# Five slab buffers instead of four for the adjacency loads of layer 0

## What was changed

A fifth slab buffer is added, the last quarter of `nat[:, 1]`. Slab n lies in buffer n % 5, with a semaphore of its own per buffer. At the start five loads are issued instead of four, and the load that follows the transposes of slab m is that of slab m + 5 instead of m + 4.

```diff
+        slabs = [nat[:, 0, k] for k in range(SB)] + [nat[:, 1, 3]]
+        NSLAB = len(slabs)
-        N16 = [nat[:, 0, k].rearrange("p (q j) -> p q j", j=NB) for k in range(SB)]
+        N16 = [m.rearrange("p (q j) -> p q j", j=NB) for m in slabs]
...
-            def adj_load(s, k):
-                pool.dma_start(nat[:, 0, k, :], adj_v[s * SB + k]).then_inc(Z[f"adj{k}"], 16)
+            def adj_load(n):
+                pool.dma_start(slabs[n % NSLAB], adj_v[n]).then_inc(Z[f"adj{n % NSLAB}"], 16)
...
-            for k in range(1, SB):
-                adj_load(0, k)
+            for n in range(1, NSLAB):
+                adj_load(n)
 
             def binarise0(s, k):
-
-                pool.wait_ge(Z[f"adj{k}"], 16 * (s + 1))
-                nc.gpsimd.tensor_scalar(N8[k], N16[k], MASK, 0.0, ALU.min, ALU.max).then_inc(Z["binned"], 1)
+                n = SB * s + k
+
+                pool.wait_ge(Z[f"adj{n % NSLAB}"], 16 * (n // NSLAB + 1))
+                nc.gpsimd.tensor_scalar(N8[n % NSLAB], N16[n % NSLAB], MASK, 0.0, ALU.min, ALU.max).then_inc(Z["binned"], 1)
 
             def next_load(s, k):
 
-                pool.wait_ge(Z["turned"], 2 * (SB * s + k + 1))
-                adj_load(s + 1, k)
+                n = SB * s + k + NSLAB
+                if n < NB:
+                    pool.wait_ge(Z["turned"], 2 * (n - NSLAB + 1))
+                    adj_load(n)
...
-                        mm = nc.tensor.transpose(rowp[m][:, P * t:P * t + P], NW[k][:, SB * m + t, :], identf[:, :])
+                        mm = nc.tensor.transpose(rowp[m][:, P * t:P * t + P], NW[(SB * s + k) % NSLAB][:, SB * m + t, :], identf[:, :])
```

More of the change, by code:

```diff
@@ L194, in build @@
         IND = nat[:, 1, 2, 2048:2048 + NB * KS].rearrange("p (b k) -> p b k", k=KS)
-        N16 = [nat[:, 0, k].rearrange("p (q j) -> p q j", j=NB) for k in range(SB)]
-        N8 = [nat[:, 0, k].bitcast(U8).rearrange("p (q j) -> p q j", j=2 * NB)[:, :, 0:NB] for k in range(SB)]
-        NW = [nat[:, 0, k].bitcast(F32).rearrange("p (q t) -> p t q", t=2 * NT) for k in range(SB)]
+        slabs = [nat[:, 0, k] for k in range(SB)] + [nat[:, 1, 3]]
+        NSLAB = len(slabs)
+        N16 = [m.rearrange("p (q j) -> p q j", j=NB) for m in slabs]
+        N8 = [m.bitcast(U8).rearrange("p (q j) -> p q j", j=2 * NB)[:, :, 0:NB] for m in slabs]
+        NW = [m.bitcast(F32).rearrange("p (q t) -> p t q", t=2 * NT) for m in slabs]
         M = [stg[:, m].rearrange("p b i -> p (b i)") for m in range(2)]
@@ L251, in build @@
             "bins", "folded", "levels", "x_ok", "e_full", "t_used", "num_ok", "nat_mm", "agg_ok",
-            "y_full", "stored0", "stored1", "adj0", "adj1", "adj2", "adj3", "left", "go", "x_again")}
+            "y_full", "stored0", "stored1", "adj0", "adj1", "adj2", "adj3", "adj4", "left", "go", "x_again")}
         C = {n: sem(n) for n in (
@@ L424, in _ @@
         def _(pool):
-            def adj_load(s, k):
-                pool.dma_start(nat[:, 0, k, :], adj_v[s * SB + k]).then_inc(Z[f"adj{k}"], 16)
+            def adj_load(n):
+                pool.dma_start(slabs[n % NSLAB], adj_v[n]).then_inc(Z[f"adj{n % NSLAB}"], 16)
             nc.gpsimd.memset(VD[:, :, :], 0.0).then_inc(Z["zeroed"], 1)
             pool.wait_ge(loaded0, 32)
-            adj_load(0, 0)
+            adj_load(0)
             pool.wait_ge(entities_loaded, 16)
-            for k in range(1, SB):
-                adj_load(0, k)
+            for n in range(1, NSLAB):
+                adj_load(n)
             def binarise0(s, k):
-                pool.wait_ge(Z[f"adj{k}"], 16 * (s + 1))
-                nc.gpsimd.tensor_scalar(N8[k], N16[k], MASK, 0.0, ALU.min, ALU.max).then_inc(Z["binned"], 1)
+                n = SB * s + k
+                pool.wait_ge(Z[f"adj{n % NSLAB}"], 16 * (n // NSLAB + 1))
+                nc.gpsimd.tensor_scalar(N8[n % NSLAB], N16[n % NSLAB], MASK, 0.0, ALU.min, ALU.max).then_inc(Z["binned"], 1)
             def next_load(s, k):
-                pool.wait_ge(Z["turned"], 2 * (SB * s + k + 1))
-                adj_load(s + 1, k)
+                n = SB * s + k + NSLAB
+                if n < NB:
+                    pool.wait_ge(Z["turned"], 2 * (n - NSLAB + 1))
+                    adj_load(n)
             def general(l):
```

## The program it belongs to

```python
Wh, We = x @ W, entity_embs @ W
scores = (Wh @ a1)[:, None] + (We @ a2)[None, :]
e = where(scores > 0, scores, 0.2 * scores)
e = where(adj > 0, e, -9e15)
h = elu(softmax(e, axis=1) @ entity_embs + x)
x = layernorm(x + h)
# layers 1 to 3: the same shape of work on x itself, with the same adj
```

## The kernel as it stood

| quantity | value |
|---|---|
| median of 3 runs | 758.54 us (757.28 to 759.46) |
| the profiled execution | 760.86 us |
| its span in the trace | 759.2 us |
| TensorE busy | 654.1 us (86%) |
| VectorE busy | 612.8 us (81%) |
| GpSimd busy | 515.2 us (68%) |
| ScalarE busy | 391.8 us (52%) |
| software DMA queue (q0) | 33.56 MB, 22.6% of 16 engines' span |

### Profiler output for the unedited kernel

The page is one execution under the profiler, slowest core; times in us unless marked ns, Lnnn a source line. Parts: engine busy times, 40 slices in busy tenths (PEclk is TensorE's granted clock), DMA queues, the critical chain, the costliest instruction groups (busy, mean ns, idle before and its releaser), DMA issues.

```text
span 759.2 us, 9524 instructions
## 1 busy us (share of the span) xinstructions
PE 654.1 (86%) x3485; PEld 237.0 (31%) x3485; DVE 612.8 (81%) x660; ACT 391.8 (52%) x953; POOL 515.2 (68%) x189
## 2 busy tenths in 40 slices
PE   2768898999999888996899989889998897999991
PEld 1523243332333332322233322322332242233330
DVE  6867475585757689968999998899999879999976
ACT  2476697998979776752521544153144514414400
POOL 2228646444625530069699998989999997999930
PEclk9988899999999998998899999999999999999995
DMA  8996979958779502072254245234434433543311
GB/s 212 193 236 130 260 202 258 241 115 235 136 197 173 161 17 95 2 277 74 98 216 161 73 155 173 106 111 171 169 113 159 166 111 112 178 155 111 112 28 31
DMA packets 27014, 112.46 MB, mean 148 GB/s; under 512 B 7376, under 2 KB 7376, under 8 KB 15568
## 3 DMA queue, kind: packets, MB, share of 16 engines
q1 hardware_dynamic: 21840, 78.21, 28.8%
q0 software_dynamic: 4608, 33.56, 22.6%
q10 hardware_dynamic: 512, 0.02, 0.0%
HBM read 127.44 MB, written 17.89 MB: 191 GB/s over the span
## 4 chain that ended last, share of the span: by engine, by line
DVE 35%; PE 19%; issue 8%; DVEq 7%; ACT 4%; POOLq 1%; POOL 1%; ACTq 0%
DVE nat L1652 22%; PE accp L594 12%; DVE ring L1934 4%; PE Wall L839 3%; PE Wall L842 1%; ACT ring L1154 1%; DVE tmp L1475 1%; DVEq L1477 1%; ACT stg L1166 1%; ACT nat L994 1%; DVE agg L1438 1%; DVEq L1554 1%; PE Rall L619 1%; DVE Rall L1462 1%; DVE fst L1485 1%
## 5 line engine op out<-in xcount | busy, mean ns | idle before, releaser
L1652 DVE SCALAR_TENSOR_TENSOR nat<-Wall,qcol,stg 128x2048 f32<-128x2048 f32 (+1 forms) x145 | 306.7, 2169 | 9.8 <-issue 5.6
L594 PE MATMUL accp<-nat 128*64 128x512 f32 x1064 | 252.0, 610 | 32.6 <-DVE nat L1652 30.8
L536 POOL TENSOR_TENSOR ring<-ring,stg 128x2048 f32<-128x2048 f32 x59 | 269.2, 4570 | 0.0
L1934 DVE SCALAR_TENSOR_TENSOR ring<-accp,ccol,stg 128x512 f32<-128x512 f32 x256 | 172.7, 744 | 59.4 <-PE Wall L842 57.1
L1154 ACT ACTIVATE ring<-ring,ycol 128x512 f32<-128x512 f32 x256 | 166.0, 725 | 38.3 <-DVE ring L1934 37.8
L528 POOL TENSOR_SCALAR ring<-drow,qcol 128x2048 f32<-128x2048 f32 x59 | 116.7, 1981 | 72.6 <-DMA drow<-rowD 57.0
L594 PEld LDWEIGHTS accp<-nat 128*64 128x64 f32 x1064 | 74.2, 138 | 190.4 <-issue 128.1
L839 PE MATMUL Wall<-ring,nat 128*64 128x512 f32 x448 | 121.5, 668 | 8.2 <-ACT ring L1154 8.2
L594 PE MATMUL accp<-ring,nat 128*64 128x512 f32 x472 | 114.3, 606 | 0.0
L439 POOL TENSOR_SCALAR nat<-nat 128x4096 uint8<-128x4096 bf16 x28 | 100.7, 3608 | 0.8 <-issue 0.2
L426 POOL DMA_DIRECT2D nat<-in_adj_dram x32 | 20.2, 634 | 99.5 <-PE Rall L791 93.9
(11 more groups left out here) (207 smaller groups left out, 455.2 us busy)
## 6 DMA issues: line engine op xcount, KB each, us to landing
stg<-maskT SPq DMA_DIRECT2D x48, 1024.0 KB, 4.8
nat<-in_adj_dram POOLq DMA_DIRECT2D x32, 1024.0 KB, 11.1
maskT<-stg SPq DMA_DIRECT2D x8, 2048.0 KB, 15.2
drow<-rowD SPq DMA_DIRECT2D x6, 1024.0 KB, 4.7
drow<-rowD SPq DMA_DIRECT2D x1, 1536.0 KB, 11.8
ring<-n_L_gnn_entity_embs_dram SPq DMA_DIRECT2D x1, 1024.0 KB, 5.3
ring<-in_x_dram SPq DMA_DIRECT2D x1, 1024.0 KB, 11.4
out_dram<-h SPq DMA_DIRECT2D x2, 512.0 KB, 3.8
```

The lines of the kernel that those rows point to most:

```text
L536: nc.gpsimd.tensor_tensor(TP[:, q % TR, :], TP[:, q % TR, :], mtile[n % MR][:, :, b % SB], ALU.mult).then_inc(C["ptiles"], 1)
L594: mm = nc.tensor.matmul(accp[c // 2][a:a + F, :], values[:, b, :], t[:, CW * c:CW * c + CW], start=(b == 0), stop=(b == NB - 1))
L1652: e = v.scalar_tensor_tensor(out=T[:, d % TR, i], in0=Wall[:, i], scalar=qcol[:, par, b:b + 1], in1=mtile[n % MR][:, i, b % SB], op0=ALU.m ...
L1934: v.scalar_tensor_tensor(out=exps[:, n % 4, k, :], in0=accp[0][:, :], scalar=ccol[:, b:b + 1], in1=M8[s % 2][:, t, :, k], op0=ALU.max, op1 ...
```

## Expected

The prediction took layer 0 to be bounded by TensorE, with full DMA rings but no steady waits for slabs. Its sum was 758.5 - 0 = 758.5 us; it predicted 758.4 us, range 756.4 to 760.6.

## On the chip

New time over old: 0.9905, so faster.

| | before | after |
|---|---|---|
| median of 6 runs | 758.71 us (757.14 to 761.15) | 750.64 us (749.27 to 753.87) |
| ratio | | 0.9905, 95% interval 0.9881 to 0.9930 |
| the profiled execution, its span | 760.86, 759.2 us | 750.21, 748.4 us |
| TensorE busy | 654.1 us | 648.1 us |

The account below looks back on a forecast made before the run.

Parts of the forecast that it names:

- That TensorE bounds layer 0 and that no binarisation waits for a slab: Layer 0, steady part: TensorE busy 174.08 of 190 us; 28 GpSimd binarisations idle 0.8 us before them, none put to a DMA.
- what is removed from the path: 0 us: Whole kernel: the fifth buffer takes no waiting off the path, so 0 us is subtracted from 758.5 us.
- a gain would need a wait that the trace does not show: Possible faster outcome, for instance through less contention late in the layer; chance 0.13 of faster by over 0.3%.
- A load still follows the transposes of the same slab, and only its number is one higher: GpSimd's load issues in layer 0: their 93.9 us wait for TensorE's transposes to free a buffer stays as it is.
- The start: First slabs: VectorE's waits of 1.37 and 0.74 us stay; the second group of four had landed when touched at 56.67 us.
- The rival: Start: fifth load, asked for at about 9 us, shares full rings with slabs two to four; 763.8 us; chance of slower 0.12.

## Review

### Why the prediction was wrong

The prediction was 758.4 us, no change, and the time was 750.64 us.

**That TensorE bounds layer 0 and that no binarisation waits for a slab** were read rightly: TensorE was busy 174 of 190 us before and 177 after, and the 28 binarisations on GpSimd waited 0.8 us in all in both kernels.

**The step that failed is "what is removed from the path: 0 us".** It looked for waits on slabs only in front of the instructions that read slabs. The wait sat in the division near the end of the layer, which reads none: GpSimd issues the last load, multiplies, and drains, and the drain holds until GpSimd's own loads have landed. Before the change that was a wait of 12.4 us, put down to "issue" in the table of GpSimd's waits:

```profile
POOL agg L496 <- issue: 12.4, 1, 12.4
```

The last four binarisations, the transposes on TensorE (2.59 us idle, then eight products in 3.56 instead of 1.94 us at 1.2 GHz) and the end of the layer hung on it. The prediction says that a gain would need a wait that the trace does not show; the trace did show it, as this row and as the largest link of the chain of waits there (12.39 us), but without naming the load.

**Main cause.** With five buffers one slab fewer is left to ask for in the last super-block, three instead of four. The rings delivered four in 25.3 us and three in 19.8 us from the first issue, so the last slab landed 5.5 us sooner against the rest of the layer, the drain came free 1.5 us after it, and TensorE no longer waited. The last stretch of the layer (between the last two guards of rows on VectorE) fell from 42.02 to 36.21 us; the idle time and the slower products named above are 4.2 of these 5.8 us. Three changes show it: with semaphores in place of the division's drains, four buffers alone reached 750.94 us; with the last four loads put back to their old places, five buffers took 755.79 us and the stretch was 41.66 us; and with four in the round and the spare quarter used for the last slab alone, so that the last group still had four, the kernel took 759.68 us, no gain at all.

**How much of the 8 us this is** is known roughly. In the traces before and after, the last stretch shrank by 5.8 us and the first by 4.2 us. Against the kernel before on the same chip, taking the drains out of four buffers gained 5.2 us (2.4 to 8.0), and putting the last four loads back lost 3.1 us of the gain (give or take 2.5). So the end is worth some 3 to 6 us, and the start the rest.

**"A load still follows the transposes of the same slab, and only its number is one higher"** was true up to the end of the round and overlooked the end: a round one longer is one load shorter in its tail, and the wait for the last transposes ahead of the division (3.02 us before) falls away with it.

**The start** was forecast as unchanged, since the first slabs come no sooner. They did not, but GpSimd's first tensor multiply came 2.8 us sooner, after standing still for 9.63 instead of 12.63 us. TensorE had waited 4.5 us for the slab that is binarised behind it. Part of that time GpSimd waits for VectorE in any case; by the record of its waiting instruction (L485 before, L490 after) that wait was over at 44.1 us before and at 45.1 us after, and the multiply came 8.3 and 4.5 us behind it. In the three traces with four buffers and a maximum over partitions ahead of the multiply this remainder was 7.3 to 8.3 us, in the five with five buffers 4.5 to 6.3 us; with the maximum left out it was 0.1 us. The first stretch was 41.56 to 43.62 us in the three and 39.20 to 40.12 us in the five. With the end put back the kernel still gained 4.1 us (2.5 to 5.8), which is this part. Why five in the round shorten the remainder stays open: the fifth slab's head start is not it, as asking for four at the start kept the whole gain (751.40 us). Between kernels without drains in the division this part did not show in the times (750.94 us with four, 751.61 with five), so its size is known to some 3 us only.

**The rival**, a fifth load that delays the first slabs on full rings, did not happen: VectorE's waits for the third and fourth slab were 1.37 and 0.74 us before, 1.37 and 0.34 us after.

### What to carry to other kernels

Before a change of loads is called worthless, look for what else on the issuing engine can wait for them: here a drain on GpSimd between a load and the next computation waited for the load, and the profile booked it as "issue" without a releaser. A wait of many us with no releaser on the chain that ends last is the first thing to explain. A hand-over by semaphore from the operation itself took the same wait of 12 us away without any buffer, which was worth 5.2 us (2.4 to 8.0) to the kernel; and where transfers come in bursts, count what is left to fetch in the last burst rather than when its last request goes out.

### What the runs showed of the hardware

A drain on GpSimd held until all slabs that GpSimd had asked for were in: the next operation came 1.4 to 1.5 us after the last landing in all eight traces of kernels with drains, at waits from 8.3 to 15.5 us; with a semaphore the wait was gone. Transfers of other engines did not hold it: the store of the mask on SyncE's queue was still moving 1.6 to 2.5 us after that operation had started. Whether the drain looks at the landing itself or at something that comes with it, no run tells apart.

GpSimd stood still for 9.6 to 12.6 us ahead of its first tensor multiply after a maximum over partitions, behind two instructions that change its configuration. The rows before:

```profile
L486 POOLq MODIFY_POOL_CONFIG  x2: 37/37/37, 39.8 to 39.9; - x2
L486 POOL TENSOR_TENSOR tmp<-h,wrow x1: 4179/4179/4179, 52.4 to 52.4; 128x2048 f32<-128x2048 f32 x1
```

The Trainium skill, "GPSIMD Engine Reference", section 2.1 Instruction dispatch, says that the first call after such a change loads code for about 6 us with no visible instruction, a figure from which the wait for an event is taken off. The trace agrees that nothing is visible. The wait for VectorE was over at 44.1 us in the trace before; from there to the multiply it was 7.3 to 8.3 us in three traces with four buffers and 4.5 to 6.3 us in five with five buffers (the DMA rings were 0.97 busy from 25 to 55 us in the kernel before). The two instructions alone cost nothing: where no maximum over partitions came between, a tensor addition followed them at once (15.36 and 15.43 us in the kernel with four buffers).

A VectorE operation of 128 x 32 elements took 0.24 us with four buffers and the maximum over partitions left out, where no binarisation ran beside it, 1.33 us before, and this long with five buffers and the maximum left out, while GpSimd binarised two slabs (56.59 to 60.20 and 60.74 to 64.35 us) beside it:

```profile
56.70 7.70 DVE L1909 TENSOR_SCALAR rcol<-scol,lev 128x32 f32<-128x32 f32 x1
```

It ended 0.05 us after the second of them, and in the eight other traces where it met a binarisation it also ended within 0.1 us after the end of one. The Trainium skill, "SBUF — State Buffer", section "SBUF: two separate sides", tells of a pair of ports that VectorE and GpSimd share under an exclusive lock; the rows fit that, and no run here isolates it.
